# A conditioned transformer layer: the score stage of attention in a new order on TensorE

## The chip, the cores and the metric

The kernel runs on the 8 cores of one Trainium2 chip, one batch element on each core, with no exchange between cores. A core has TensorE (matrix products), VectorE, ScalarE, GpSimd and SyncE (transfers here). The metric is the device time of the slowest core in microseconds (us).

## The reference

x is (8, 256, 256). Each batch element gets one layer, and x is added once more around it. D is 256, there are 16 heads of 16, the hidden width is 1024, everything is float32.

```python
def _tc_rmsnorm(x, t, gw, gb, bw, bb):
    g = (t @ gw.T + gb)[:, None, :]
    b = (t @ bw.T + bb)[:, None, :]
    inv_rms = jax.lax.rsqrt(jnp.mean(x * x, axis=-1, keepdims=True) + EPS)
    return g * x * inv_rms + b
# attention: q, k, v = x @ Wq.T, x @ Wk.T, x @ Wv.T, split into 16 heads
attn = jnp.einsum('blhd,bmhd->bhlm', q, k) / scale      # scale = 4
p = jax.nn.softmax(attn, axis=-1)
o = jnp.einsum('bhlm,bmhd->blhd', p, v).reshape(B, L, D)   # then o @ Wo.T
def _swiglu(x, gate_w, hid_w, out_w):
    return jax.nn.silu(x @ gate_w.T) * (x @ hid_w.T) @ out_w.T
x = x + _attention(_tc_rmsnorm(x, t, g1w, g1b, b1w, b1b), Wq, Wk, Wv, Wo)
return x + _swiglu(_tc_rmsnorm(x, t, g2w, g2b, b2w, b2b), gate_w, hid_w, out_w)
# and around the layer: x + layer(x)
```

## The kernel before

Each core holds its 256 rows as 2 tiles of 128 rows. The order of the work is written out by hand for each engine; the engines meet through semaphores, each engine runs its own list strictly by that list, and a wait holds up all that stands behind it on its engine.

**The attention.** The 16 heads are handled four at a time in 4 steps. A step has four 32-row blocks j = 0 to 3, each with one head; a product takes the 64 rows that hold its block (`rows_of_two(j)`), so blocks 0 and 1 use rows 0 to 63 of the array and blocks 2 and 3 rows 64 to 127. The other block's rows are masked to zero in `q_part`. For every head TensorE does two things. `scores(n)` (L208, n = 4 x step + block) writes the scores with queries on the partitions, two products of 256 columns, for nothing but the row maxima: VectorE reads them from PSUM with a maximum along the row (L597). `scores_t` (L281) writes the transposed scores, keys on the partitions, in two halves m of the keys, each as a product with `k_hi` and one with `k_lo` (k in two rounded parts), and leaves the sum open. The maxima of four heads are turned by two transposes (`turn_maxima`, L262), VectorE adds them to the low part of q (`add_shift`, L604) and `shift_scores_t` (L291) subtracts them from the transposed scores, which closes the sum. `finish_scores_t` is: shift of m = 0, transposed scores of m = 1, shift of m = 1. The four blocks are two pairs, `PAIRS = ((0, 2), (1, 3))`, one block from each half of the array; after each pair ScalarE takes two exponentials from PSUM (L502). `probs_v` (L311) multiplies the probabilities by V; a column of ones beside V gives the sums of the softmax. The last step's is `last_probs_v` (L322). The normal scores have two banks in turn (`S_BANK`), so score n waits until the maximum of score n - 2 is read (`maxed`).

**Behind it.** VectorE normalises the first eight heads (`normalise(0)`), computes g and b of the second norm (`condition(1)`, L581 and L583), writes the norm's eps into the last column of the output projection's two banks (`place_eps`, L632), and normalises the rest (`normalise(1)`: s_pack L613, s_swap L620, reciprocal L624, o_norm L629). TensorE meanwhile adds x into the output projection's banks (`skip`, L328, which waits for eps), multiplies by Wo (`out_proj`, L332), and does fillers that keep its clock (`keep_clock`, L216). ScalarE copies the odd heads' sums (`odd_part`, L517), squares the rows (L465), the second norm follows, and the feed-forward (L341, L348 up; L375, L377 down).

**Weights of the feed-forward.** Each of the three is split into a rounded part on ScalarE (`split_hi`, L474, 128x2048 at once) and a rest on GpSimd (`split_lo`, L721). The third, OUT, is read from the first down tile on, which follows the fifth up tile.

## Time and profile before

| what | us |
|---|---|
| median of 3 runs (lowest, highest) | 67.14 (66.89, 67.2) |
| the profiled execution | 66.67 |
| its span on the slowest core, core 0 | 64.4 |
| spans of the 8 cores | 61.2 to 64.4 |
| mean granted clock, core 0 (cores 2, 4, 5: 1.000) | 0.968 |
| TensorE busy on core 0 | 55.5 (86%) |
| VectorE, ScalarE, GpSimd busy | 36.0, 30.2, 25.9 |

The profile is that of core 0. Times in the rows are us from the start of the span. A row of the order of time gives start, duration, engine, line, operation, the tile written and the tiles read, and how many instructions are merged in it; in brackets is the idle time of the engine ahead of it and what ended that. In the rows a float32 product counts as two instructions. `PE` is TensorE's matmul, `DVE` VectorE, `ACT` ScalarE, `POOL` GpSimd. A row of stages gives the stretch, its length, the busy time of each engine with the number of instructions, the granted clock, and the share and rate of the transfers.

### The profile page before, as it was taken

The page shows a single profiled execution, that of the slowest core. Times are in us where ns is not written, and L with a number is a line of the kernel's source. Part 1 is how long each engine was busy: PE and PEld are TensorE (multiplying, and loading weights), DVE is VectorE, ACT ScalarE, POOL GpSimd, SP SyncE. Part 2 cuts the span into 40 slices and gives each one's busy share as a digit, 9 for nine tenths or more (in the row PEclk, how much of TensorE's full clock was granted, in tenths as well). Part 3 has the DMA queues.
Part 4 walks back from the last instruction along what each step waited for, and adds up shares of the span by engine and source line. Part 5 has one row for each costly group of instructions (what it writes and reads, how often), then busy time and mean ns, then how long its engine had stood idle before and what let it go on. Part 6 is the DMA issues. An engine that isn't in the chain of part 4 may idle for free.

```text
span 64.4 us, 1411 instructions; the slowest of 8 cores (61.2 to 64.4 us)
## 1 busy us (share of the span) xinstructions
PE 55.5 (86%) x453; PEld 44.9 (70%) x453; DVE 36.0 (56%) x88; ACT 30.2 (47%) x61; POOL 25.9 (40%) x31
## 2 busy tenths in 40 slices
PE   3996079999999999996997459999999999999920
PEld 2672067867679677674583348768999999999910
DVE  1704530067687578646239999266409897674220
ACT  0713330847916799969299950446023322012020
POOL 1000400049999999999999507060000000000000
PEclk9999985699999999999999999999999999999997
DMA  0597999999960000000000000000000000000004
GB/s 0 127 191 233 275 333 305 336 336 315 294 252 10 0 0 5 0 0 5 10 0 0 0 0 0 0 0 0 0 10 0 0 0 0 0 10 0 0 4 158
DMA packets 2006, 5.17 MB, mean 80 GB/s; under 512 B 208, under 2 KB 1104, under 8 KB 1616
## 3 DMA queue, kind: packets, MB, share of 16 engines
q1 hardware_dynamic: 1712, 4.85, 25.4%
q10 hardware_dynamic: 288, 0.24, 1.5%
q8 instruction: 4, 0.07, 0.4%
q14 instruction: 2, 0.02, 0.1%
HBM read 4.83 MB, written 0.26 MB: 79 GB/s over the span
## 4 chain that ended last, share of the span: by engine, by line
PE 70%; DMA 7%; issue 7%; ACT 6%; DVE 3%; POOL 1%; DVEq 0%; ACTq 0%; POOLq 0%
PE bank L341 12%; PE bank L233 9%; DMA x_sb<-x 7%; PE bank L208 7%; PE bank L375 6%; PE bank L348 6%; PE bank L281 6%; PE bank L328 4%; PE bank L240 4%; PE bank L311 3%; PE bank L291 3%; PE bank L377 3%; PE bank L332 3%; PE bank L216 2%; PE bank L262 2%
## 5 line engine op out<-in xcount | busy, mean ns | idle before, releaser
L721 POOL TENSOR_TENSOR ffn_lo<-ffn_raw,ffn_hi 128x2048 fp32r<-128x2048 f32 x3 | 13.7, 4601 | 0.0
L597 DVE TENSOR_REDUCE maxima<-bank 128x2 f32<-128x512 f32 x16 | 10.3, 685 | 2.7 <-PE bank L208 2.7
L502 ACT ACTIVATE probs<-bank 128x512 f32<-128x512 f32 x16 | 8.5, 610 | 2.7 <-PE bank L291 2.7
L216 PE MATMUL bank<-const-bfloat16-1.0 128*128 128x256 bf16 x41 | 7.4, 348 | 1.1 <-PEq L754 1.1
L341 PE MATMUL bank<-h_hi,ffn_hi 128*128 128x256 f32 x32 | 8.1, 281 | 0.0
L565 ACT ACTIVATE silu<-bank 128x256 f32<-128x256 f32 x8 | 3.1, 385 | 10.7 <-PE bank L348 10.7
L341 PE MATMUL bank<-h_hi,ffn_lo 128*128 128x256 f32 x32 | 8.1, 279 | 0.0
L216 PEld LDWEIGHTS bank<-const-bfloat16-1.0 128*128 128x128 bf16 x41 | 4.9, 123 | 3.1 <-issue 1.5
L281 PE MATMUL bank<-q_part,k_hi 64*128 64x256 f32 x32 | 5.7, 311 | 0.7 <-ACT probs L502 0.5
L341 PEld LDWEIGHTS bank<-h_hi,ffn_hi 128*128 128x128 f32 x32 | 6.0, 188 | 0.2 <-issue 0.2
L341 PEld LDWEIGHTS bank<-h_hi,ffn_lo 128*128 128x128 f32 x32 | 6.0, 188 | 0.0
L233 PE MATMUL bank<-h_t,wqk_sb 128*128 128x256 f32 x16 | 5.6, 510 | 0.4 <-ACT h_t L528 0.4
L348 PE MATMUL bank<-h_lo,ffn_hi 128*128 128x256 f32 x32 | 5.8, 279 | 0.0
L474 ACT ACTIVATE ffn_hi<-ffn_raw 128x2048 fp32r<-128x2048 f32 x3 | 5.8, 1935 | 0.0
L685 DVE TENSOR_TENSOR act_hi<-bank,silu 128x256 fp32r<-128x256 f32 x8 | 3.4, 420 | 4.3 <-ACT silu L565 4.3
L208 PE MATMUL bank<-k_hi,q_part 64*128 64x256 f32 x32 | 5.7, 298 | 0.0
L291 PE MATMUL bank<-q_shift,k_shift 64*128 64x256 f32 x32 | 5.4, 303 | 0.0
L208 PEld LDWEIGHTS bank<-k_hi,q_part 64*128 64x128 f32 x32 | 4.4, 185 | 1.2 <-issue 1.2
L281 PE MATMUL bank<-q_part,k_lo 64*128 64x256 f32 x32 | 5.1, 278 | 0.0
L233 PEld LDWEIGHTS bank<-h_t,wqk_sb 128*128 128x128 f32 x16 | 4.0, 264 | 1.5 <-issue 0.6
L348 PEld LDWEIGHTS bank<-h_lo,ffn_hi 128*128 128x128 f32 x32 | 4.7, 188 | 0.0
L696 POOL TENSOR_TENSOR inv_rms<-mean_sq,minus_half 128x1 f32<-128x1 f32 (+1 forms) x3 | 1.8, 601 | 7.0 <-ACT act_squares L465 7.0
(87 smaller groups left out, 105.5 us busy)
## 6 DMA issues: line engine op xcount, KB each, us to landing
ffn_raw<-w_gate SPq DMA_DIRECT2D x1, 1024.0 KB, 8.9
ffn_raw<-w_hid SPq DMA_DIRECT2D x1, 1024.0 KB, 11.7
ffn_raw<-w_out SPq DMA_DIRECT2D x1, 1024.0 KB, 14.4
wqk_sb<-w_qk SPq DMA_DIRECT2D x2, 256.0 KB, 5.4
x_sb<-x SPq DMA_DIRECT2D x1, 256.0 KB, 4.6
wv_sb<-w_v SPq DMA_DIRECT2D x1, 256.0 KB, 6.0
wo_sb<-w_o SPq DMA_DIRECT2D x1, 256.0 KB, 13.8
y<-y_sb SPq DMA_DIRECT2D x2, 128.0 KB, 1.7
```

The source lines that it names most:

```text
L208: last = nc.tensor.matmul(out, w, m, start=(n == 0), stop=(n == len(passes) - 1))
L216: nc.tensor.matmul(bank[free_bank][:, 1, :], ones_k, ones_n, start=True, stop=True)
L233: last = nc.tensor.matmul(bank[QK_BANK[a][which]][:, 0, :], wqk_sb[a][:, k, half(which)], h_t[0][:, k, :], start=(k == 0), stop=(k == KT - 1))
L281: nc.tensor.matmul(bank[T_BANK[2 * pair + i]][:, m, :], k_part[a][rows_of_two(j), half(m)], q_part[a][e][j % 2][rows_of_two(j), :], start= ...
L291: last = nc.tensor.matmul(bank[T_BANK[2 * pair + i]][:, m, :], k_shift[a][e][j % 2][rows_of_two(j), half(m)], q_shift[a][e][rows_of_two(j) ...
L341: nc.tensor.matmul(bank[UP_BANK[m % len(UP_BANK)]][:, w - GATE, :], kept(w, w_part, KT)[:, k, half(m)], h2_hi[:, k, :], start=(k == 0 and ...
L348: last = nc.tensor.matmul(bank[UP_BANK[m % len(UP_BANK)]][:, w - GATE, :], kept(w, 0, KT)[:, k, half(m)], h2_lo[:, k, :], start=False, sto ...
L375: nc.tensor.matmul(bank[Y_BANK[t]][:, 0, :], act_hi[:, m, half(t)], w_part[:, m, :], start=False, stop=False)
L474: nc.scalar.activation(ffn_hi[w][:, :], ffn_raw[w][:, :], ACT.Copy).then_inc(ffn_hi_done[w], 1)
L502: e = nc.scalar.activation(probs[step % 2][:, j, :, :], bank[T_BANK[2 * pair + i]][:, :, :], ACT.Exp, scale=DH ** -0.5)
L597: nc.vector.reduce_max(maxima[e][:, :, j, SHIFT_ROW[e]:SHIFT_ROW[e] + 1], bank[S_BANK[n % 2]][:, :, :], AX.X) \
L721: nc.gpsimd.tensor_tensor(ffn_lo[w][:, :], ffn_raw[w][:, :], ffn_hi[w][:, :].bitcast(F32), ALU.subtract) \
```

## The change

The change reorders work and moves a few pieces to other places of their engines' lists. The mathematics is the same. On TensorE:

- Blocks are taken in the order `ORDER = (2, 0, 3, 1)`, and score n is written as two halves (`scores_half`). Score 2 gets bank 6; later scores alternate as before.
- `scores_and_scores_t` puts one product of a score and one product of transposed scores of the other half of the array by turns. Of a step, the transposed scores of m = 0 are shared with scores of the next step (first pair) or of the one after it (second pair).
- The turning of a step's maxima comes first, and the last halves of the step before it (`finish_scores_t(step - 1, 1)`) stand behind it.
- V is projected ahead of the first turning in three products of four, the last in step 0. Probabilities times V follow one step after their own step.

On VectorE one maximum of the next step is read ahead of `add_shift`; `condition(1)` stands ahead of the last `add_shift`; `place_eps` stands inside `normalise(0)`. On ScalarE each `split_hi` is two instructions of 1024 columns; those of the third weight stand behind `odd_part`; the Silu table load stands ahead of the first Silu; `place_v` is earlier and `parts(0)` is between the exponentials of step 2. On GpSimd `split_lo(OUT)` is last.

```diff
+ORDER = (2, 0, 3, 1)
-        S_BANK, T_BANK, V_BANK = (0, 1), (2, 3, 4, 5), 7
+        S_BANK, T_BANK, V_BANK = (0, 1, 6) + (0, 1) * 7, (2, 3, 4, 5), 7
+            def scores_half(n, t):
+                step, u = divmod(n, BLOCKS)
+                a, e = divmod(step, 2)
+                j = ORDER[u]
+                if t == 0:
+                    if u % 2 == 0:
+                        pe.wait_ge(q_part_ready[e], 2 * a + u // 2 + 1)
+                    if u == 0 and e == 0:
+                        pe.wait_ge(k_hi_ready[a], 1)
+                    if n == 3 or n == 4:
+                        pe.wait_ge(maxed, n - 2)
+                    elif n > 4:
+                        pe.wait_ge(maxed, n - 1)
...
+            def free_t_banks(step, pair):
+                n = 2 * step + pair
+                if pair == 0 and step % 2 == 0:
+                    pe.wait_ge(k_lo_ready, step // 2 + 1)
+                if n >= 2:
+                    pe.wait_ge(exp_done, n - 1)
...
+            def scores_and_scores_t(low, high, step, pair):
+                free_t_banks(step, pair)
+                for t, k_part in enumerate((k_hi, k_lo)):
+                    if low is not None:
+                        scores_half(low, t)
+                    score_t(step, pair, 0, 1, k_part)
+                for t, k_part in enumerate((k_hi, k_lo)):
+                    if high is not None:
+                        scores_half(high, t)
+                    score_t(step, pair, 0, 0, k_part)
...
             scores(0)
             scores(1)
+            scores(2)
             project_qk(1, 1, k_done)
-            scores(2)
             scores(3)
+            project_v(0, 0)
+            project_v(0, 1)
+            scores(4)
+            project_v(1, 0)
             for step in range(STEPS):
                 nxt = BLOCKS * (step + 1)
                 more = step + 1 < STEPS
-                scores_t(step, 0, 0)
+                turn_maxima(step)
+                if step > 0:
+                    finish_scores_t(step - 1, 1)
+                scores_and_scores_t(nxt + 1 if more else None, nxt + 2 if more else None, step, 0)
                 if step == 0:
-                    for k in range(KT):
-                        project_v(0, k)
-                turn_maxima(step)
-                if more:
-                    scores(nxt)
-                    scores(nxt + 1)
-
-                if step < KT:
-                    project_v(1, step)
-                else:
-                    probs_v(step - 2)
+                    project_v(1, 1)
                 finish_scores_t(step, 0)
                 if more:
-                    scores(nxt + 2)
                     scores(nxt + 3)
-                scores_t(step, 1, 0)
-                finish_scores_t(step, 1)
+                if 0 < step < STEPS - 1:
+                    probs_v(step - 1)
+                scores_and_scores_t(None, nxt + BLOCKS if step + 2 < STEPS else None, step, 1)
+            finish_scores_t(STEPS - 1, 1)
             probs_v(STEPS - 2)
...
             for step in range(STEPS):
+                nxt = BLOCKS * (step + 1)
+                if step + 1 < STEPS:
+                    row_max(nxt)
+                else:
+                    condition(1)
                 add_shift(step)
...
             normalise(0)
-            condition(1)
-
-            for t in range(TT):
-                place_eps(t)
             normalise(1)
```

TensorE at the start of step 2 before (`bank6` holds the turned maxima, banks 0 and 1 the scores, banks 2 to 5 the transposed scores, bank 7 the output of the attention):

```order
L262 MATMUL bank6<-const_sb,maxima0 128x128 [waits maxed]
L262 MATMUL bank6<-const_sb,maxima0 128x128
L208 MATMUL bank0<-k_hi1,q_part110 128x256 [waits q_part_ready1,maxed]
L208 MATMUL bank0<-k_hi1,q_part110 128x256
L208 MATMUL bank1<-k_hi1,q_part111 128x256 [waits q_part_ready1,maxed]
L208 MATMUL bank1<-k_hi1,q_part111 128x256
L311 MATMUL bank7<-probs0,v_aug 32x256 [waits exp_done,v_placed]
L311 MATMUL bank7<-probs0,v_aug 32x256 x7
L291 MATMUL bank2<-q_shift10,k_shift100 128x256 [waits k_shift_ready,shift_added]
L291 MATMUL bank3<-q_shift10,k_shift100 128x256
```

TensorE at the same place now, from the end of the last halves of step 1 on:

```order
L322 MATMUL bank4<-q_shift01,k_shift011 128x256
L322 MATMUL bank5<-q_shift01,k_shift011 128x256
L260 MATMUL bank0<-k_hi1,q_part110 128x256 [waits k_lo_ready,exp_done,maxed]
L293 MATMUL bank3<-q_part100,k_hi1 128x256
L260 MATMUL bank0<-k_hi1,q_part110 128x256
L293 MATMUL bank3<-q_part100,k_lo1 128x256
L260 MATMUL bank1<-k_hi1,q_part111 128x256 [waits q_part_ready1,maxed]
L293 MATMUL bank2<-q_part100,k_hi1 128x256
L260 MATMUL bank1<-k_hi1,q_part111 128x256
L293 MATMUL bank2<-q_part100,k_lo1 128x256
L322 MATMUL bank2<-q_shift10,k_shift100 128x256 [waits k_shift_ready,shift_added]
```

Four scores in a row behind the turning have become two scores, each with a transposed score beside it; the probabilities times V no longer stand between them and the shifts.

VectorE from the last shift to the normalisation of the second half, before:

```order
L604 SCALAR_TENSOR_TENSOR q_shift<-q_lo,const_sb,bank 128x256 [waits max_turned,q_lo_ready]
L613 SCALAR_TENSOR_TENSOR s_pack<-bank,const_sb,s_part 128x128 [waits parts_ready,pv_done]
L613 SCALAR_TENSOR_TENSOR s_pack<-bank,const_sb,s_part 128x128 [waits pv_done]
L616 SCALAR_TENSOR_TENSOR o_pack<-bank,const_sb,o_part 128x256
L620 STREAM_SHUFFLE s_swap<-s_pack 128x128 [waits s_packed] x2
L624 RECIPROCAL s_inv<-s_swap 128x128 [waits swapped] x2
L629 TENSOR_TENSOR o_norm<-o_pack,s_inv 128x128 [waits inverted,o_packed] x2
L581 TENSOR_TENSOR cond_product<-cond_sb 128x260 [waits cond_loaded0,cond_loaded1]
L583 TENSOR_REDUCE gb<-cond_product 128x4 [waits gb_product]
L632 MEMSET bank 128x1 x2
L613 SCALAR_TENSOR_TENSOR s_pack<-bank,const_sb,s_part 128x128 [waits parts_ready,pv_done]
```

VectorE in the same stretch now:

```order
L614 TENSOR_TENSOR cond_product<-cond_sb 128x260 [waits cond_loaded0,cond_loaded1]
L616 TENSOR_REDUCE gb<-cond_product 128x4 [waits gb_product]
L637 SCALAR_TENSOR_TENSOR q_shift<-q_lo,const_sb,bank 128x256 [waits max_turned,q_lo_ready]
L646 SCALAR_TENSOR_TENSOR s_pack<-bank,const_sb,s_part 128x128 [waits parts_ready,pv_done]
L646 SCALAR_TENSOR_TENSOR s_pack<-bank,const_sb,s_part 128x128 [waits pv_done]
L649 SCALAR_TENSOR_TENSOR o_pack<-bank,const_sb,o_part 128x256
L653 STREAM_SHUFFLE s_swap<-s_pack 128x128 [waits s_packed] x2
L670 MEMSET bank 128x1 [waits o_packed]
L670 MEMSET bank 128x1
L662 RECIPROCAL s_inv<-s_swap 128x128 [waits swapped] x2
L667 TENSOR_TENSOR o_norm<-o_pack,s_inv 128x128 [waits inverted,o_packed] x2
L646 SCALAR_TENSOR_TENSOR s_pack<-bank,const_sb,s_part 128x128 [waits parts_ready,pv_done]
```

The product and the sum of g and b have moved ahead of the last shift, and the two writes of eps ahead of the two reciprocals.

## Rows read from the trace of the kernel before

**Rows 1.** Stages of core 0: two steps, then the end of the attention.

```profile
21.54:25.71 4.17, 4.04 (x39) 3.10 (x37) 2.97 (x5) 4.17 (x8) 4.17 (x4) 1.00 0.01 2
25.71:30.63 4.92, 4.38 (x52) 3.19 (x51) 2.97 (x5) 4.41 (x7) 4.92 (x2) 1.00 0.01 2
...
35.13:37.85 2.72, 1.08 (x33) 0.85 (x33) 2.62 (x10) 2.08 (x4) 1.23 (x1) 1.00 0.00 0
```

**Rows 2.** Order of time on TensorE, up to behind the first turning.

```profile
13.61 0.73 PE L208 MATMUL bank<-k_hi,q_part 64*128 64x256 f32 x4
14.27 1.13 PE L233 MATMUL bank<-h_t,wqk_sb 128*128 128x256 f32 x4
15.33 0.79 PE L208 MATMUL bank<-k_hi,q_part 64*128 64x256 f32 x4
...
17.39 0.40 PE L262 MATMUL bank<-const_sb,maxima 128*128 128x128 f32 x2
17.72 0.74 PE L208 MATMUL bank<-k_hi,q_part 64*128 64x256 f32 x4
```

**Rows 3.** Order of time on TensorE in the third step.

```profile
26.74 1.07 PE L311 MATMUL bank<-probs,v_aug 128*32 128x256 f32 x16
27.74 0.39 PE L291 MATMUL bank<-q_shift,k_shift 64*128 64x256 f32 x2
...
28.31 0.28 PE L208 MATMUL bank<-k_hi,q_part 64*128 64x256 f32 x1
28.32 0.38 PE L281 MATMUL bank<-q_part,k_hi 64*128 64x256 f32 x1
28.43 0.28 PE L208 MATMUL bank<-k_hi,q_part 64*128 64x256 f32 x1
```

**Rows 4.** Order of time on TensorE at the end of the attention and behind it.

```profile
35.13 1.08 PE L322 MATMUL bank<-probs,v_aug 128*32 128x128 f32 x32 [0.36 <-ACT probs L502]
37.85 1.10 PE L328 MATMUL bank<-x_sb,const_sb 128*128 128x256 f32 x4 [1.63 <-DVE bank L632]
...
40.51 1.04 PE L332 MATMUL bank<-wo_sb,o_norm 128*128 128x256 f32 x4
```

**Rows 5.** Order of time on VectorE.

```profile
17.98 0.48 DVE L604 SCALAR_TENSOR_TENSOR q_shift<-q_lo,const_sb,bank 128x256 fp32r<-128x256 f32 x1 [0.75 <-PE bank L262]
18.38 1.28 DVE L597 TENSOR_REDUCE maxima<-bank 128x2 f32<-128x512 f32 x2
...
36.68 0.42 DVE L581 TENSOR_TENSOR cond_product<-cond_sb 128x260 f32<-128x260 f32 x1
...
37.57 0.35 DVE L613 SCALAR_TENSOR_TENSOR s_pack<-bank,const_sb,s_part 128x128 f32<-128x128 f32 x1
...
37.83 0.35 DVE L613 SCALAR_TENSOR_TENSOR s_pack<-bank,const_sb,s_part 128x128 f32<-128x128 f32 x1
...
40.45 0.29 DVE L629 TENSOR_TENSOR o_norm<-o_pack,s_inv 128x128 f32<-128x128 f32 x1 [0.17 <-DVE s_inv L624]
```

**Rows 6.** Order of time on ScalarE.

```profile
28.97 2.07 ACT L502 ACTIVATE probs<-bank 128x512 f32<-128x512 f32 x4 [0.51 <-PE bank L291]
...
35.74 1.28 ACT L549 ACT_TABLE_LOAD   x1
...
41.20 0.39 ACT L465 ACTIVATE act_squares<-bank 128x257 f32<-128x257 f32 x1 [2.56 <-PE bank L332]
...
47.76 0.38 ACT L565 ACTIVATE silu<-bank 128x256 f32<-128x256 f32 x1 [2.85 <-PE bank L348]
```

**Rows 7.** The page's costliest groups: busy, mean ns of one, idle before.

```profile
L721 POOL TENSOR_TENSOR ffn_lo<-ffn_raw,ffn_hi 128x2048 fp32r<-128x2048 f32 x3 | 13.7, 4601 | 0.0
...
L474 ACT ACTIVATE ffn_hi<-ffn_raw 128x2048 fp32r<-128x2048 f32 x3 | 5.8, 1935 | 0.0
```

**Rows 8.** Order of time on GpSimd: the second norm's reciprocal roots.

```profile
41.82 1.06 POOL L696 TENSOR_TENSOR inv_rms<-mean_sq,minus_half 128x1 f32<-128x1 f32 x2 [1.76 <-ACT act_squares L465]
```

More of the change, by code:

```diff
@@ L590, in row_max @@
             def row_max(n):
-                step, j = divmod(n, BLOCKS)
-                e = step % 2
-                if j == 0 and step >= 2:
+                step, u = divmod(n, BLOCKS)
+                e, j = step % 2, ORDER[u]
+                if u == 0 and step >= 2:
                     dve.wait_ge(max_turned, step - 1)
                 dve.wait_ge(scores_done, n + 1)
-                nc.vector.reduce_max(maxima[e][:, :, j, SHIFT_ROW[e]:SHIFT_ROW[e] + 1], bank[S_BANK[n % 2]][:, :, :], AX.X) \
+                nc.vector.reduce_max(maxima[e][:, :, j, SHIFT_ROW[e]:SHIFT_ROW[e] + 1], bank[S_BANK[n]][:, :, :], AX.X) \
                     .then_inc(maxed, 1)
@@ L621, in normalise @@
                         .then_inc(swapped, 1)
+                if a == 0:
+                    dve.wait_ge(o_packed, 1)
+                    for t in range(TT):
+                        place_eps(t)
                 for t in range(TT):
@@ L750, in _ @@
                 invert_rms(1, t, t + 1)
+            split_lo(OUT)
 def build_program(arrays):
```

65 lines of the change are left out of this document (30 added, 35 removed).

## The prediction

> **What bounds the kernel now.** I read the view of the cores first, to know which core and clock the page shows; then the chain of work that ended last, to see what sets the end; then the stages cut at the four turnings of the maxima; then the instructions in order of time on each engine. The chain runs on TensorE for 70% of the span. The reader is to see in the stages that TensorE is the busy engine of the attention (4.04 of 4.17 us, then 4.38 of 4.92) and that one stretch is different: between 35.13 and 37.85 TensorE works 1.08 us of 2.72 [rows 1]. There its next product, the skip of x into the output projection's bank, waits 1.63 us for VectorE's write of eps into that bank (helper place_eps) [rows 4]. VectorE is late because it normalises the first half, forms the second norm's g and b, and only then writes eps. So two things can give time: a shorter attention, and this wait.
>
> **The units.** A 64-row product of 256 columns starts 0.12 us after the one before it in the same half of the array (28.31, 28.43), and the two halves work side by side: at 28.31 a score (L208, rows 64 to 127) and at 28.32 a transposed score (L281, rows 0 to 63) start together, although four score products stand ahead of the second in the program [rows 3]. I call 0.117 us a slot. Four scores of one half alone take 0.66 us up to the next full-width product (13.61 to 14.27) where four slots are 0.47, so leaving the halves costs 0.20; coming back costs 0.10 (27.74 to 28.31 is 0.57 for four slots) [rows 2, 3]. A turning is 0.34 (17.39 to 17.72), probabilities times V 1.00 (26.74 to 27.74). Two full-width products of the projection take 1.06 (14.27 to 15.33), and I count V's alike, 0.53 each, as they have the same shape [rows 2, 3]. A row maximum is 0.64, adding the shift 0.40 of VectorE, with 0.15 to 0.2 from a product's end to it and 0.1 back [rows 5]. Two exponentials take 0.97 (four in 2.07, pipelined) [rows 6].
>
> The Trainium skill's TensorEngine Tiling (Array Packing), section Key Properties, says that changing the tiling mode drains the array. The trace agrees, with the 0.20 above. It speaks against this change: V's products are now in three places instead of one run and two singles, and the stretch before the first turning leaves the halves twice more; both are in my sum by the row.
>
> The Trainium skill's TensorE: Matmul & The Clock Gate, section The mechanism, says that matmuls keep program order in start and end. The rows disagree (28.32 against 28.31, above). By the page the changed kernel's three blocks of lone transposed scores (two of one half, then two of the other) would be a slot longer each, 0.35 in all; I go by the rows.
>
> **The attention, walked through in the new order** (times on the clock of rows 2).
> - Up to the first turning: scores 0, 1, 2 are four slots, because score 1 sits in the other half: 0.67, as the four products before. Projection 1.06, score 3 0.5 (two slots and both switches), two V products 1.06, score 4 0.5, one V product 0.6. From 13.61 the first turning comes at 18.0; before it was 17.39. That is 0.6 lost, but three of the four V products are done.
> - Step 0: turning 0.34, four slots shared by scores 5, 6 and the first transposed scores 0.67, the last V product 0.63, first half finished 0.57: 20.2. Then score 7, and the turning waits for its maximum. On VectorE: shift until 18.95, maximum 5 to 19.6, 6 to 20.25, 7 from 20.75, when score 7 is there, to 21.4. Second turning 21.5; before 21.54 [rows 1]. The lost 0.6 is back, and all of V is done.
> - Step 1: turning 0.34, the four slots put behind it 0.57, shared slots 0.47, finish 0.47: 23.35. Score 11 waits for maximum 9 (ends 23.6) and starts at 23.7: 0.43; probabilities times V 1.0; then 0.77 for four slots with both switches. Third turning 25.9; before 25.71. But one block of probabilities times V is already behind it, four slots are not.
> - Step 2: 0.34, 0.57, 0.47, 0.47: 27.75. Score 15 waits for maximum 13 (28.0): starts 28.1, 0.43, then 1.0, then two slots with switches 0.5. Fourth turning 30.05; before 30.63.
> - Step 3: 0.34 and 0.57, then exponentials of step 2's second pair from 31.25 to 32.2; g and b (0.89, 36.68 to 37.57 [rows 5]) now lie on VectorE ahead of the shift, from 29.4 to 30.3, while the turning ends at about 30.6, so they are hidden; if maximum 15 came 0.3 later they would not be. The shift is ready at 31.15, as TensorE gets there; 31.7. The second pair waits for the exponentials (32.35), six slots, 0.20: 33.2; probabilities times V 1.0 and two fillers 0.3: the last product block starts at 34.55. Its exponentials end at about 34.3, so it is TensorE's own work that sets it.
>
> Before it started at 35.13 [rows 4], so this walk gives 0.6. It has no stalls of which I know no cause, and the trace has some: 0.51 idle ahead of the exponentials at 28.97 of which a start 0.1 after the product would explain only a fifth [rows 6]. I take 0.35 of the 0.6 as lost to such things, so 0.25 of gain; bounds 0.8 (the walk, and a stall of the old order gone) and minus 0.6 (each step's two waits for a maximum 0.2 to 0.3 longer).
>
> **The end of the attention.** In the new order eps is written after the first half's shuffles. VectorE starts that half once the last shift is added, near 31, and needs some 1.3 us to the write: 32.5, three us before it is wanted. So the 1.63 us wait goes. What is late next: TensorE does skip, projection, skip, each 0.86 to 0.89 (three from 37.85 to 40.51 [rows 4]), then the second tile of the last projection 0.43 later. VectorE needs 2.91 from the start of the second s_pack to the end of o_norm (37.83 to 40.74 [rows 5]) and now starts it at once, 0.1 after the last product. If TensorE ends the attention at 35.95 (36.2 minus 0.25), its own work brings it to the last projection at 39.05, VectorE lets it start at about 39.15. Before it was 40.95. The tail gives 1.8 minus the 0.25 already counted, 1.55.
>
> **The other moves.** ScalarE: the third weight's split (1.94 [rows 7]) leaves the attention and stands between o_odd and the first square. o_odd ends about 36.7, the split 38.65; the square is wanted 0.69 after the projection at 38.6 (41.20 against 40.51 [rows 4, 6]), so 39.3: hidden with 0.6 to spare. Its cover is TensorE's skips. The Silu table load (1.28) leaves the place ahead of o_odd and stands ahead of the first Silu, where ScalarE idles 2.85 [rows 6]: hidden, 1.3 left. The two halves of a split cost an instruction more and let exponentials in between; no gain beyond the walk. GpSimd: the third split (4.6 [rows 7]) starts after the second reciprocal root, which ended at 42.88 [rows 8], and ends at 47.5, before even the first Silu (47.76); its reader comes four tiles later. Cost nothing; without that slack each us would count.
>
> **Sum.** 0.25 + 1.55 = 1.8, plus about 0.1 for the late exponentials' stall that may not recur: 1.9. The profiled execution took 66.67 us with a span of 64.4 (2.3 around it, unchanged): 64.8. The median of the runs shown is 67.14, 0.47 above it; on that scale I predict **65.2 us**. Bounds: 0.8 + 1.55 and a little from the stalls is 2.8, giving 64.3; minus 0.6 + 1.55 is 0.95, giving 66.2.
>
> **Rivals.**
> 1. The maxima bind. VectorE's four maxima and shift are 2.96 us a step (2.97 in both stages of rows 1) and in the new order scores 7, 11 and 15 wait for a maximum just read. If each handover costs 0.2 to 0.3 more, the attention gets 0.6 longer and only the wait's 1.55 comes: 66.2. For: VectorE already idled 0.4 to 0.8 for scores. Against: those waits have slack in step 2 by the walk.
> 2. More than the walk: the shared slots also take away waits between steps (before, TensorE idled 4.92 - 4.38 = 0.54 us in the third stage [rows 1]) and the stalls go with them, 0.9 more than forecast: 64.3.
> 3. ScalarE's queue: if o_odd comes 1 us late, the split of the third weight pushes the square by 0.4: 65.6. For: the split now has one chance to fit. Against: 0.6 of slack.
> 4. Slower than before. A score closes its sum at once and a transposed score leaves its open, and the new order changes half at every product. If such a change cost what leaving the halves costs, 0.2, the shared blocks (seven changes in each of three long ones, three in each of three short ones, 30) would add 30 x 0.20 = 6 us, less the forecast 1.9: 71.2. It decides from 0.06 a change on. For: no row shows these two kinds alternating by program order. Against: 28.31 and 28.32 start together, one of each kind.
> 5. The change does less than it says: the array overlapped halves by itself, so the new order of scores is worth nothing and eps alone moves: 67.14 - 1.55 = 65.6, within my range.
>
> **How the numbers follow.** The forecast's own range, 64.7 to 65.8, holds rival 5, together 0.58. Rival 1 0.20, rival 2 0.10, rival 3 0.04, rival 4 0.05, and 0.03 for several of them cancelling the gain. Faster or slower by less than 0.5%, 0.34 us, is what a measurement of this kernel can't tell from no change. Faster 0.90, same 0.05, slower 0.05. The range for 8 in 10 goes from 64.2 to 66.4.
>
> **What would show it.** Right: no wait of TensorE's skip for VectorE after the last probabilities times V, and the last projection released by VectorE's o_norm or TensorE itself within 0.2 us; turnings near 18.0, 21.5, 25.9 and 30.05 after a first score at 13.61; scores and transposed scores starting together; square and first Silu released by TensorE as before. Wrong: fourth turning later than 30.9 (rival 1), a square whose idle time is nil behind the split (rival 3), neighbours of different half more than 0.12 apart (rival 4), or a dip of the granted clock within the attention, for which the trace gives no sign.

## The result, and the profile after

The changed kernel took 75.03 us (median of 4 runs, 74.64 to 75.29), the kernel before 67.17 beside it (66.89 to 67.36): 1.129 times as long, 95% interval 1.116 to 1.142. The forecast was 65.2 with a range to 66.4. It was wrong in its sign: the kernel is slower by 13%. The executions of a program fall into a faster and a slower state; a ratio and its interval, here and below, use the fast ones alone, a median is that of all, and "no interval" means that too few were fast. The profiled execution took 75.29 us; its page is of core 5.

The page of the kernel after: the header, the granted clock in 40 slices of 1.8 us, and two of the costliest groups (columns as in [rows 7]).

```profile
span 73.0 us, 1417 instructions; the slowest of 8 cores (67.7 to 73.0 us)
...
PEclk9999555599999999999559999975558999999998
...
L225 PE MATMUL bank<-const_sb,x_scaled 128*128 128x128 f32 x8 | 2.1, 388 | 7.6 <-DVE x_scaled L606 4.2
...
L322 PE MATMUL bank<-q_shift,k_shift 64*128 64x256 f32 x32 | 5.5, 331 | 1.8 <-DVE q_shift L637 1.8
```

Two waits of TensorE are new: 4.2 us for x_scaled, 1.8 us for the last shift. Behind each of them, and only there (besides the projections at the start), the granted clock reads 5, its lower level of 1.2 GHz.

Behind the second wait, the first 16 products of the feed-forward's up stage in the chain of work that ended last (start, duration, what):

```profile
51.76 3.41 PE bank L372 x16
```

The cause is visible when VectorE and GpSimd are read side by side. The kernel after in order of time, VectorE:

```profile
30.44 2.70 DVE L614 TENSOR_TENSOR cond_product<-cond_sb 128x260 f32<-128x260 f32 x1
...
33.59 0.47 DVE L637 SCALAR_TENSOR_TENSOR q_shift<-q_lo,const_sb,bank 128x256 fp32r<-128x256 f32 x1
...
44.74 4.51 DVE L606 TENSOR_SCALAR x_scaled<-x,inv_rms 128x256 f32<-128x256 f32 x1 [0.28 <-POOL inv_rms L735]
```

and GpSimd:

```profile
23.76 9.10 POOL L760 TENSOR_TENSOR ffn_lo<-ffn_raw,ffn_hi 128x2048 fp32r<-128x2048 f32 x2
...
43.44 1.20 POOL L735 TENSOR_TENSOR inv_rms<-mean_sq,minus_half 128x1 f32<-128x1 f32 x2 [1.56 <-ACT act_squares L494]
44.60 4.50 POOL L760 TENSOR_TENSOR ffn_lo<-ffn_raw,ffn_hi 128x2048 fp32r<-128x2048 f32 x1
```

The product of `condition(1)`, 0.42 us in [rows 5], takes 2.70 here. It starts inside GpSimd's second split and ends at 33.14, 0.28 after the split's end at 32.86. The scaling of x takes 4.51, starts 0.14 after the third split's start and ends at 49.25, 0.15 after its end at 49.10. In the kernel before, VectorE's instructions of these two kinds stand at the splits' end or behind it:

```profile
22.70 13.66 POOL L721 TENSOR_TENSOR ffn_lo<-ffn_raw,ffn_hi 128x2048 fp32r<-128x2048 f32 x3
...
36.22 0.55 DVE L629 TENSOR_TENSOR o_norm<-o_pack,s_inv 128x128 f32<-128x128 f32 x2
...
42.99 0.35 DVE L573 TENSOR_SCALAR x_scaled<-x,inv_rms 128x256 f32<-128x256 f32 x1 [0.34 <-POOL inv_rms L696]
```

The third split ends at 36.36. The first o_norm starts 0.14 ahead of that and is not held to any extent that shows; the condition product follows at 36.68 [rows 5], and the scaling at 42.99, when GpSimd has nothing left to split.

TensorE, in order of time (a score is two products, so the "four scores in a row" told of above are four products of two scores):

```profile
27.92 0.28 PE L260 MATMUL bank<-k_hi,q_part 64*128 64x256 f32 x1
27.92 0.28 PE L293 MATMUL bank<-q_part,k_hi 64*128 64x256 f32 x1
...
34.20 0.39 PE L322 MATMUL bank<-q_shift,k_shift 64*128 64x256 f32 x2 [1.76 <-DVE q_shift L637]
...
36.18 1.93 PE L342 MATMUL bank<-probs,v_aug 128*32 128x256 f32 x16
...
38.42 1.08 PE L353 MATMUL bank<-probs,v_aug 128*32 128x128 f32 x32
39.43 1.13 PE L359 MATMUL bank<-x_sb,const_sb 128*128 128x256 f32 x4
...
42.13 1.23 PE L363 MATMUL bank<-wo_sb,o_norm 128*128 128x256 f32 x4
...
49.39 0.66 PE L225 MATMUL bank<-const_sb,x_scaled 128*128 128x128 f32 x2 [4.24 <-DVE x_scaled L606]
```

The skip at 39.43 no longer waits for the write of eps (1.63 in [rows 4]). Probabilities times V at 36.18 take 1.93 where they took 1.07 [rows 3], by the lower clock. In the stages (columns of [rows 1]; the first holds the shift's wait, the second that of x_scaled) the mean clock is 0.77 and 0.88, where the stages shown in [rows 1] have 1.00:

```profile
31.10:38.42 7.32, 5.56 (x54) 3.47 (x52) 6.37 (x16) 4.03 (x9) 1.76 (x1) 0.77 0.01 2
39.43:51.40 11.97, 7.73 (x43) 6.19 (x39) 9.39 (x15) 5.53 (x12) 6.89 (x6) 0.88 0.00 0
```

The two spans differ by 8.6 us: each is that of its slowest core. Taken apart at TensorE's own marks: the first score starts 1.32 later (14.93 against 13.61; in the kernels below, which don't differ there, it lies between 12.8 and 14.6, so that part varies by core and execution). From the first score to the last probabilities times V 23.49 against 21.52 us: 1.97 lost. From there to the last projection 3.71 against 5.38: 1.67 given back, by the eps wait. From the last projection to the end 30.87 against 23.89: 6.98 lost.

### The profile page after: what moved, and what is told of

Read it like the earlier page. It is cut to its first block, busy times and chain, and to the rows that moved or that the text cites. A ratio compares the mean times of both kernels' runs of the same rounds, so it can differ in the third digit from the quotient of the medians.

```text
span 73.0 us, 1417 instructions; the slowest of 8 cores (67.7 to 73.0 us)
## 1 busy us (share of the span) xinstructions
PE 58.9 (81%) x453; PEld 47.3 (65%) x453; DVE 42.7 (59%) x88; ACT 31.2 (43%) x64; POOL 25.9 (36%) x31
## 4 chain that ended last, share of the span: by engine, by line
PE 66%; DVE 14%; DMA 7%; issue 4%; ACT 3%; POOL 2%; DVEq 0%; POOLq 0%; ACTq 0%
PE bank L372 12%; PE bank L235 8%; DMA x_sb<-x 7%; DVE x_scaled L606 6%; PE bank L379 5%; PE bank L260 5%; PE bank L406 5%; PE bank L359 5%; PE bank L342 4%; DVE cond_product L614 4%; PE bank L293 4%; PE bank L242 3%; PE bank L322 3%; DVE maxima L630 3%; PE bank L408 3%
## 5 line engine op out<-in xcount | busy, mean ns | idle before, releaser
L372 PE MATMUL bank<-h_hi,ffn_hi 128*128 128x256 f32 x32 | 9.8, 324 | 0.0
L372 PE MATMUL bank<-h_hi,ffn_lo 128*128 128x256 f32 x32 | 9.5, 313 | 0.0
L225 PE MATMUL bank<-const_sb,x_scaled 128*128 128x128 f32 x8 | 2.1, 388 | 7.6 <-DVE x_scaled L606 4.2
L372 PEld LDWEIGHTS bank<-h_hi,ffn_hi 128*128 128x128 f32 x32 | 7.2, 225 | 0.1
L372 PEld LDWEIGHTS bank<-h_hi,ffn_lo 128*128 128x128 f32 x32 | 7.2, 224 | 0.1
L225 PEld LDWEIGHTS bank<-const_sb,x_scaled 128*128 128x128 f32 x8 | 1.2, 193 | 8.1 <-issue 8.0
L293 PE MATMUL bank<-q_part,k_hi 64*128 64x256 f32 x32 | 6.3, 315 | 0.0
L504 ACT ACTIVATE ffn_hi<-ffn_raw 128x1024 fp32r<-128x1024 f32 x6 | 6.1, 1059 | 0.0
L293 PE MATMUL bank<-q_part,k_lo 64*128 64x256 f32 x32 | 5.9, 294 | 0.0
L322 PEld LDWEIGHTS bank<-q_shift,k_shift 64*128 64x128 f32 x32 | 3.5, 202 | 2.8 <-issue 2.8
## 6 DMA issues: line engine op xcount, KB each, us to landing
ffn_raw<-w_out SPq DMA_DIRECT2D x1, 1024.0 KB, 14.6
```

The lines of the kernel that those rows point to most:

```text
L293: nc.tensor.matmul(bank[T_BANK[2 * pair + i]][:, m, :], k_part[a][rows_of_two(j), half(m)], q_part[a][e][j % 2][rows_of_two(j), :], start= ...
L322: last = nc.tensor.matmul(bank[T_BANK[2 * pair + i]][:, m, :], k_shift[a][e][j % 2][rows_of_two(j), half(m)], q_shift[a][e][rows_of_two(j) ...
L372: nc.tensor.matmul(bank[UP_BANK[m % len(UP_BANK)]][:, w - GATE, :], kept(w, w_part, KT)[:, k, half(m)], h2_hi[:, k, :], start=(k == 0 and ...
L504: nc.scalar.activation(ffn_hi[w][:, cols], ffn_raw[w][:, cols], ACT.Copy).then_inc(ffn_hi_done[w], 1)
```

## The experiments

Theory L: an instruction of VectorE that takes two inputs from SBUF, or scales from SBUF to SBUF, stands still while GpSimd splits a weight. The change moved one of VectorE's instructions into a split (the condition) and one split onto an instruction of VectorE (x_scaled), and the clock's loss follows from the two waits. The rivals: the new order on TensorE costs by itself; ScalarE's late split; the clock falls for a reason of its own.

### Each of the two moves alone, on the kernel before

**e9**: only the third weight's splits late.

```diff
             exps(1, 1)
-            split_hi(OUT)
             exps(2, 0)
...
             odd_part()
+            split_hi(OUT)
...
             split_lo(HID)
-            split_lo(OUT)
             finish_first_half()
...
                 invert_rms(1, t, t + 1)
+            split_lo(OUT)
```

> The kernel before with one part of the change alone: the third weight's split behind odd_part on ScalarE and last on GpSimd. Theory L: x_scaled of the second norm takes 4.5 us instead of 0.35, the clock halves in TensorE's wait of 4.2 and the up stage begins at half speed: 67.2 + 4.2 + 1.5 = 72.9 us, less up to 0.5 for exponentials that no longer wait behind ScalarE's split. If the collision needed the new order of the scores: 67.

Measured: 72.68 us (72.19 to 77.32) against 67.35, ratio 1.081 (1.067 to 1.094). Order of time, core 2:

```profile
41.74 4.50 POOL L721 TENSOR_TENSOR ffn_lo<-ffn_raw,ffn_hi 128x2048 fp32r<-128x2048 f32 x1
...
41.88 4.50 DVE L573 TENSOR_SCALAR x_scaled<-x,inv_rms 128x256 f32<-128x256 f32 x1 [0.34 <-POOL inv_rms L696]
...
46.53 0.66 PE L223 MATMUL bank<-const_sb,x_scaled 128*128 128x128 f32 x2 [4.12 <-DVE x_scaled L573]
```

The whole pattern of the second norm comes with this move, and 5.3 us, without any of the new order on TensorE.

**e10**: only `condition(1)` ahead of the last `add_shift`.

```diff
             for step in range(STEPS):
+                if step + 1 == STEPS:
+                    condition(1)
                 add_shift(step)
...
             normalise(0)
-            condition(1)
```

> The kernel before with another part alone: condition(1) ahead of the last add_shift, GpSimd in the middle of its second split with the third right behind. Theory L, and as e4 showed without a gap between two GpSimd instructions: cond_product starts near 30.2 and ends only with GpSimd's third split at 36.4, about 6.2 us; TensorE's shift of step 3 waits some 4.8 us, the clock halves: 67.2 + 4.8 + 1.5 = 73.5 us, less 0.9 for the earlier eps. If VectorE got its turn at the end of the second split (31.9), 68 to 69.

Measured: 73.27 us (72.42 to 74.38) against 67.35; no interval could be formed, but the lowest run is 5 us above the median of before. Core 1:

```profile
23.41 13.56 POOL L722 TENSOR_TENSOR ffn_lo<-ffn_raw,ffn_hi 128x2048 fp32r<-128x2048 f32 x3
...
30.96 6.29 DVE L581 TENSOR_TENSOR cond_product<-cond_sb 128x260 f32<-128x260 f32 x1
...
38.32 0.58 PE L291 MATMUL bank<-q_shift,k_shift 64*128 64x256 f32 x2 [5.33 <-DVE q_shift L604]
```

With three splits in a row the product of 0.42 us takes 6.29. It starts in the second split and stays out through the third as well: it doesn't get in where one split ends and the next starts.

### Is it the port, the place or the size?

**e1**: in the kernel after, x is scaled from its PSUM bank instead of its SBUF copy.

```diff
-            scale_rows(1, x1[:, 1, :])
+            scale_rows(1, x1_bank(1)[:, 0:D])
```

> The changed kernel with one operand moved: VectorE's x_scaled of the second norm reads the rows from the output projection's PSUM bank instead of from x1 in SBUF. Theory L (VectorE and GpSimd exclude each other: some VectorE operations with all their inputs in SBUF cannot start until the GpSimd operation under way has ended): x_scaled falls from 4.51 us to under 0.6 although GpSimd's third split starts at the same time, TensorE's 4.24 us wait for it goes, the clock no longer halves in the up stage (first 16 products 1.96 instead of 3.41), total near 75.0 - 4.1 - 1.5 = 69.4 us. Theory B (the two share bandwidth, each is slowed in proportion): x_scaled is still slowed to several times 0.35, since its output goes to SBUF. Theory C (TensorE's clock is the cause, the waits follow from it): x_scaled stays at 4.5.

Measured: 69.44 us (69.21 to 70.05) against 66.52, ratio 1.044 (1.028 to 1.061): slower than before, and 5.6 us less than the kernel after. Core 0:

```profile
44.08 4.57 POOL L760 TENSOR_TENSOR ffn_lo<-ffn_raw,ffn_hi 128x2048 fp32r<-128x2048 f32 x1
...
44.22 0.48 DVE L606 TENSOR_SCALAR x_scaled<-bank,inv_rms 128x256 f32<-128x256 f32 x1 [0.28 <-POOL inv_rms L735]
...
46.46 2.79 DVE L718 TENSOR_TENSOR h_lo<-h_t,h_hi 128x256 fp32r<-128x256 f32 x2
```

This tells theory L from the rivals set down beside it: the same split is running, the result goes to the same place, only the source is another, and 4.51 becomes 0.48. ScalarE's late split stands where it stood in the kernel after, so the wait isn't its doing. The next instruction with two SBUF inputs, h_lo (0.76 for both), now meets the same split and takes 2.79; TensorE waits 1.0 us for it, which the expectation didn't hold, so that its sum came out to a few hundredths is in part luck.

**e3**: in the kernel after, `condition(1)` between `normalise(0)` and `normalise(1)`, where it stood before.

```diff
-                else:
-                    condition(1)
                 add_shift(step)
...
             normalise(0)
+            condition(1)
             normalise(1)
```

> The changed kernel with condition(1) between normalise(0) and normalise(1) as before, eps still early. GpSimd has ended its second split by then. Theory L: cond_product falls from 2.70 us to 0.42, the last shift's 1.76 us wait of TensorE goes and with it the halved clock over the last probabilities times V (1.86 back to 1.0): about 75.0 - 1.8 - 1.5 = 71.7; x_scaled still 4.5. Theory B: the same wait goes too, since VectorE's time with GpSimd busy is left out; Theory C: no change beyond 0.3 us.

Measured: 71.62 us (70.58 to 74.0) against 66.52, ratio 1.079 (1.052 to 1.106). Core 1:

```profile
34.38 0.42 DVE L614 TENSOR_TENSOR cond_product<-cond_sb 128x260 f32<-128x260 f32 x1
```

With the second split over, the product is back at 0.42 and the shift's wait gone; x_scaled still takes 4.50, and its wait is untouched.

**e4**: in the kernel after, the third weight's splits early again (ScalarE's two halves around `exps(2, 0)`, GpSimd's directly behind the second).

```diff
             exps(1, 1)
+            split_hi(OUT, 0)
             exps(2, 0)
+            split_hi(OUT, 1)
...
             odd_part()
-            split_hi(OUT, 0)
-            split_hi(OUT, 1)
...
             split_lo(HID)
+            split_lo(OUT)
             finish_first_half()
...
-            split_lo(OUT)
```

> The changed kernel with the third weight's split back in the attention on ScalarE (its two halves around the first exponentials of step 2) and third on GpSimd as before, so that GpSimd is idle at the second norm. condition(1) stays ahead of the last shift. Theory L: x_scaled 0.35, the 4.24 wait and the halved clock behind it go: 75.0 - 4.2 - 1.6 = 69.2; cond_product still waits for the second split's end, about 2.7. If eps and the second half's normalisation were hurt by GpSimd's third split (until about 37), it would be more. Theory B: both VectorE operations ahead of 37 slow down a little, x_scaled is full speed.

Measured: 73.06 us (72.35 to 73.91) against 66.52, ratio 1.091 (1.064 to 1.119): a miss of 3.9. I had expected the condition to be held as in the kernel after, until the end of the split it falls into. Core 3:

```profile
23.40 13.57 POOL L760 TENSOR_TENSOR ffn_lo<-ffn_raw,ffn_hi 128x2048 fp32r<-128x2048 f32 x3
...
29.99 7.26 DVE L614 TENSOR_TENSOR cond_product<-cond_sb 128x260 f32<-128x260 f32 x1
```

It was held to the end of the whole row of splits. x_scaled was free, but what it gave went to the first place. So putting either move back alone, as e3 and e4 do, leaves the kernel slower than before.

**e11**: in the kernel after, each GpSimd split as four instructions of 512 columns (their readers wait for all four).

```diff
-                nc.gpsimd.tensor_tensor(ffn_lo[w][:, :], ...)
+                for c in range(4):
+                    cols = slice(512 * c, 512 * c + 512)
+                    nc.gpsimd.tensor_tensor(ffn_lo[w][:, cols], ...)
```

> The changed kernel with each of GpSimd's three splits in four instructions of 512 columns, about 1.15 us each. If VectorE gets its turn whenever a GpSimd instruction ends: cond_product and x_scaled take at most 1.3 us more than alone, 75.0 - 1.0 - 3.2 - 1.5 = about 69.5. If GpSimd keeps VectorE out as long as its next instruction is ready, both stay at about 2.7 and 4.5, and the time at 75.

Measured: 71.29 us (71.22 to 71.4) against 67.35, ratio 1.062 (1.045 to 1.079), between the two answers. Core 0:

```profile
22.95 9.94 POOL L762 TENSOR_TENSOR ffn_lo<-ffn_raw,ffn_hi 128x512 fp32r<-128x512 f32 x8
...
29.34 3.83 DVE L614 TENSOR_TENSOR cond_product<-cond_sb 128x260 f32<-128x260 f32 x1
...
46.02 5.21 POOL L762 TENSOR_TENSOR ffn_lo<-ffn_raw,ffn_hi 128x512 fp32r<-128x512 f32 x4
...
46.16 1.27 DVE L606 TENSOR_SCALAR x_scaled<-x,inv_rms 128x256 f32<-128x256 f32 x1 [0.60 <-POOL inv_rms L735]
...
48.51 1.28 POOL L762 TENSOR_TENSOR ffn_lo<-ffn_raw,ffn_hi 128x512 fp32r<-128x512 f32 x1
49.20 0.89 DVE L718 TENSOR_TENSOR h_lo<-h_t,h_hi 128x256 fp32r<-128x256 f32 x1
49.76 1.47 POOL L762 TENSOR_TENSOR ffn_lo<-ffn_raw,ffn_hi 128x512 fp32r<-128x512 f32 x1
50.00 1.50 DVE L718 TENSOR_TENSOR h_lo<-h_t,h_hi 128x256 fp32r<-128x256 f32 x1
```

(The last four rows show the third and fourth piece of the third split and the two h_lo one by one.)

The scaling gets its turn after one piece (1.27 us). The condition's product doesn't: it meets a piece at 29.34, stays out through two more, and ends 0.28 after the last of the row (32.89). h_lo also has two SBUF inputs, yet its first instruction gets its turn at the end of the piece that it meets: it ends at 50.09, 0.3 after that piece, and the next piece takes 1.47 instead of 1.28. The second h_lo is held by that last piece and ends 0.3 after its end at 51.23. All 8 cores show the same. So pieces cure the scaling, help h_lo in part, and do nothing for the product.

### The clock's share

**e2**: in the kernel after, 50 filler products instead of 14 in the second norm, so that TensorE is busy through most of the wait.

```diff
-CLOCK_START, CLOCK_TURN, CLOCK_EXP, CLOCK_NORM = 22, 3, 2, 14
+CLOCK_START, CLOCK_TURN, CLOCK_EXP, CLOCK_NORM = 22, 3, 2, 50
```

> The changed kernel with 36 more fillers ahead of the second turning (CLOCK_NORM 50 instead of 14), 0.12 us each, which fill the 4.24 us in which TensorE waits for x_scaled. Theory L: x_scaled stays 4.5 us and the turning still waits for it, but the up stage runs at the full clock: 1.5 to 1.7 us less, 73.4. Theory C: x_scaled itself gets short, 69 or less. It prices the part of the loss that the halved clock behind the wait is.

Measured: 71.76 us (71.43 to 72.91) against 66.52, ratio 1.075 (1.065 to 1.085). The page's clock row and the chain:

```profile
PEclk9999955999999999999559999999999999999999
```

```profile
49.41 1.96 PE bank L372 x16
```

x_scaled is held as long as before (4.51), yet the first 16 products of the up stage take 1.96 instead of 3.41. From the end of x_scaled to the end of the span it is 21.1 us (47.99 to 69.1) instead of 23.7 (49.25 to 73.0): the clock behind the second wait was worth 2.6 us by the profiles and 3.6 by the ratios (1.129 - 1.075 of 67.2). I had allowed 1.6.

### The parts that had been forecast

**e6**: the new order of TensorE, maxima and banks alone; eps, condition and table load at their old places, the third weight early (the edit in part).

```diff
-                if a == 0:
-
-                    dve.wait_ge(o_packed, 1)
-                    for t in range(TT):
-                        place_eps(t)
...
             normalise(0)
+            condition(1)
+            for t in range(TT):
+                place_eps(t)
             normalise(1)
```

> Only TensorE's new order, with the maxima and the banks that belong to it and the exponentials' list of the changed kernel; eps, condition(1), the Silu table load and the third split stand where they stood before. The walk gives 0.25 us less than before by the attention alone, 66.9, bounds 66.3 to 67.7; the wait for eps of about 1.6 us stays. Rival: the shared slots are worth more than 0.8 us, 66.3 or less; other rival: they cost, above 67.5.

Measured: 67.16 us (66.53 to 68.03) against 67.36 (66.02 to 69.63), no interval; no difference that these runs can tell. Core 0:

```profile
32.55 0.39 PE L293 MATMUL bank<-q_part,k_hi 64*128 64x256 f32 x2 [0.91 <-ACT probs L532]
...
34.62 2.00 DVE L662 TENSOR_TENSOR o_norm<-o_pack,s_inv 128x128 f32<-128x128 f32 x2
...
37.69 1.10 PE L359 MATMUL bank<-x_sb,const_sb 128*128 128x256 f32 x4 [1.69 <-DVE bank L665]
```

The attention is 0.12 shorter from the first score to the last probabilities times V (21.40 against 21.52), and the wait for eps stands. Two things keep the order's gain from showing. TensorE waits 0.91 for exponentials that stand behind ScalarE's third split (0.52 in e3 and e8, where that split or half of it is later). And o_norm of the first half is held, 2.00 instead of 0.55, until GpSimd's third split ends at 36.26; eps stands behind it on VectorE's list, so an earlier end of TensorE's work could not have brought it forward.

**e7**: the kernel before with eps inside `normalise(0)` and `condition(1)` behind `normalise(1)`.

```diff
+                if a == 0:
+                    dve.wait_ge(o_packed, 1)
+                    for t in range(TT):
+                        place_eps(t)
...
             normalise(0)
-            condition(1)
-
-            for t in range(TT):
-                place_eps(t)
             normalise(1)
+            condition(1)
```

> The kernel before with only VectorE's end of the attention changed: eps written inside normalise(0), ahead of the reciprocals, and condition(1) behind normalise(1). TensorE's order is the old one. The 1.63 us wait for eps goes; VectorE starts the second half 0.9 us earlier, at 36.6 instead of 37.57, so the last projection can start 0.95 earlier: 67.17 - 0.95 = 66.2 us. If the whole 1.63 came it would be 65.5; if VectorE's end is what counts and something else holds it, 67.1.

Measured: 66.78 us (65.67 to 66.97) against 67.36, no interval. Core 1:

```profile
36.93 1.13 PE L328 MATMUL bank<-x_sb,const_sb 128*128 128x256 f32 x4
...
40.17 1.35 PE L332 MATMUL bank<-wo_sb,o_norm 128*128 128x256 f32 x4 [0.39 <-POOL o_norm L733]
```

The skip doesn't wait; the last projection starts 1.16 earlier from the first score (25.74 against 26.90), not 1.6, as o_norm is next. The median fell 0.6, less than the lowest and highest of either kernel lie apart.

**e5**: e4 with `condition(1)` behind `normalise(1)`, so both places are mended.

```diff
-                else:
-                    condition(1)
...
             normalise(1)
+            condition(1)
```

> The changed kernel without its two collisions: the third weight's split as in e4, and condition(1) behind normalise(1), where VectorE idles about 1 us for the squares and GpSimd is idle. The order of TensorE and the early eps stay. If the walk of the prediction was right but for the two collisions, this gives its number, 65.2 us (64.5 to 66): last probabilities times V about 0.3 us earlier than before, no wait for eps, last projection 1.5 to 1.9 earlier. Rival: a third loss is hidden behind the two, then it stays above 67.

Measured: 65.82 us (65.19 to 68.52) against 67.36, no interval; within the 64.5 to 66 expected. Core 7:

```profile
22.74 13.64 POOL L759 TENSOR_TENSOR ffn_lo<-ffn_raw,ffn_hi 128x2048 fp32r<-128x2048 f32 x3
...
34.84 1.89 DVE L667 TENSOR_TENSOR o_norm<-o_pack,s_inv 128x128 f32<-128x128 f32 x2
```

A third place: in the shorter attention the first half's o_norm (0.55 alone) starts before the third split ends at 36.38 and is held too.

**e8**: e5, and the third weight split by GpSimd in two halves, the first behind the other splits, the second after the norm's last h_lo (edit against e5; `split_lo_half` takes 1024 columns, and the first down tile waits for both).

```diff
-            exps(1, 1)
             split_hi(OUT, 0)
+            exps(1, 1)
             exps(2, 0)
-            split_hi(OUT, 1)
...
             odd_part()
+            split_hi(OUT, 1)
...
-            split_lo(OUT)
+            split_lo_half(OUT, 0)
...
+            pool.wait_ge(h2_lo_ready[0], 1)
+            split_lo_half(OUT, 1)
```

> e5 with one more collision taken out. In e5 VectorE's o_norm of the first half took 1.89 us for two (0.55 before), from 34.84 to the end of GpSimd's third split. Here GpSimd does only the first 1024 columns of the third weight before the end of the attention (done by 34.2) and the rest after VectorE's last h_lo; ScalarE splits the two parts ahead of exps(1, 1) and behind odd_part. Theory L: o_norm 0.55, the second half's s_pack right after the last probabilities times V, the last projection 1.0 to 1.2 earlier than in e5; GpSimd's last part fits between h_lo and the first act_lo, so nothing else is held up: 65.8 - 1.1 = 64.7 us. Rival: the second part runs into act_lo and takes back up to 1 us: 65.5 or more.

Measured: **65.35 us (64.66 to 65.61) against 67.35, ratio 0.970 (0.952 to 0.988)**: faster than the kernel before, though the interval leaves open whether by 2%, and far faster than the kernel after. It is 0.65 above the 64.7 expected. Core 1, whose granted clock reads 9 in all 40 slices:

```profile
32.46 2.39 POOL L765 TENSOR_TENSOR ffn_lo<-ffn_raw,ffn_hi 128x1024 fp32r<-128x1024 f32 x1
...
34.85 0.55 DVE L667 TENSOR_TENSOR o_norm<-o_pack,s_inv 128x128 f32<-128x128 f32 x2
...
41.93 0.35 DVE L606 TENSOR_SCALAR x_scaled<-x,inv_rms 128x256 f32<-128x256 f32 x1 [0.28 <-POOL inv_rms L734]
...
45.02 2.40 POOL L765 TENSOR_TENSOR ffn_lo<-ffn_raw,ffn_hi 128x1024 fp32r<-128x1024 f32 x1 [3.19 <-DVE h_lo L717]
```

GpSimd does the same work in the same total time, at two places where VectorE has nothing of the two kinds to do; none of VectorE's instructions is held on this core (on six others the first o_norm still meets the end of the half split and takes 0.39 to 0.46, for 0.23 here). Against e5 the last projection starts 0.8 earlier from the first score (24.80 against 25.60), where 1.0 to 1.2 was expected, and the second half of the split ends at 47.42 without holding anything. From the end of x_scaled (42.28) to the end of the span it is 21.1 us, as in e2.

## Why the prediction was wrong

**The step that failed: other engines' moves "cost nothing".** The prediction said that "g and b (0.89 ...) now lie on VectorE ahead of the shift ... so they are hidden". That was worked out from VectorE's and TensorE's rows with the durations of [rows 5], and took for granted that an instruction lasts as long at its new place. There it took 2.70 for 0.42. It said of GpSimd's third split "Cost nothing; without that slack each us would count", looking only for who waits for the split, not for who runs beside it. By its own numbers the split would start at 42.88, and the scaling stood at 42.99 in the trace. That was 4.2 us. No rival held a collision of VectorE and GpSimd, and so none reached this time; the slower rival was on TensorE. The sum of what was missed, on core 5: the shift's wait 1.76 and the slower products right behind it some 0.6 (23.49 against e8's 21.09 from the first score to the last probabilities times V, 2.40 in all), the wait for x_scaled 4.24, the clock behind it 2.6. That is 9.2, against the 9.68 between the medians of the kernel after and e8, which also differ in where the third weight is split.

The rows that should have warned stood in the trace of before: all three splits ran from 22.70 to 36.36, and the three instructions concerned stood at their end or behind it (o_norm at 36.22, the condition at 36.68, x_scaled at 42.99). An instruction that is moved is to be laid against what the *other* engines do at the new time, also those that it has no semaphore with.

The Trainium skill's SBUF — State Buffer, section Who interferes with whom, says that VectorE and GpSimd share one pair of ports as an exclusive lock, which VectorE needs for an instruction with two SBUF inputs beside a GpSimd instruction that reads SBUF, or for tensor_scalar and copies in a two-port mode; whoever issues second is fully blocked. The runs agree (x_scaled 4.51 from SBUF and 0.48 from PSUM beside the same split), and row maxima and the shift, with one tensor in SBUF or PSUM only, kept their 0.69 and 0.47. By that rule, both of the change's moves would have been priced before any run: 4.2 for x_scaled, and up to the splits' end for the condition. I didn't draw on it. The same page says that whoever issues first has the pair for the whole instruction. The scaling and h_lo in e11 agree, as each gets in when the piece that it met ends; the condition's product doesn't, held through a whole row in e4, e10 and e11 (7.26 and 6.29 us, and 3.83 beside pieces of 1.28), so for it the measurement decides.

**The clock.** The prediction gave a dip of the granted clock within the attention as a sign of being wrong, "for which the trace gives no sign", but put no price on it. A wait of TensorE has two prices: its length, and the products behind it at the lower level.

**The walk through the attention: the size about right, its source mostly another.** Forecast from the first score: turnings at 4.39, 7.89, 12.29 and 16.44 us. Kernel after: 4.19, 7.72, 12.04, 16.17. e8: 4.18, 7.71, 12.04, 16.23. Every one is 0.17 to 0.27 early, against a walk that had no stalls in it. From the fourth turning to the last probabilities times V the walk had 4.50; e8 takes 4.86 and e6 5.26, so the last step gives that back. Over the whole attention e8 needs 21.09 against 21.52 before: 0.43 of gain for 0.25 forecast. But the new order is the smaller part of it. With the third weight's splits early, the old order takes 21.52 and the new one 21.40 (e6) and 21.41 (e5); with them late, the old order takes 21.20 (e9) and the new one 21.03 (e3). So the order gives 0.1 to 0.2, and the splits' later place 0.3 to 0.4, on one core of one execution each. The rows say which engine's split it is: in the last step TensorE waits for ScalarE's exponentials 0.91 in e6 and 0.52 in e3, and in the old order's third step 0.54 in the kernel before and 0.19 in e9. The forecast had given ScalarE's move no gain of its own. That the total came near the forecast is thus in part luck.

**Eps: right where nothing else binds.** No wait of the skip at 39.43. "What is late next" was VectorE's o_norm by the forecast: in e7 the last projection waits 0.39 for GpSimd's half of o_norm. In e8 it starts 2.10 earlier from the first score (24.80 against 26.90) where 1.8 had been forecast.

**ScalarE: hidden as forecast, by 0.48 for the square.** The square waits for the projection, not the split, and the table load is over before the first Silu (in e8, without the waits, 1.34 ahead of it, where 1.3 was forecast). ScalarE after:

```profile
40.35 1.99 ACT L504 ACTIVATE ffn_hi<-ffn_raw 128x1024 fp32r<-128x1024 f32 x2
42.82 0.39 ACT L494 ACTIVATE act_squares<-bank 128x257 f32<-128x257 f32 x1 [0.48 <-PE bank L363]
...
50.97 1.28 ACT L592 ACT_TABLE_LOAD   x1
```

**The rivals.** Rival 1 (the maxima bind): no; the second turning waits 0.48 for its maximum, but the turnings are not late. Rival 2 (the shared slots give more than the walk): no; the order alone gives 0.1 to 0.2. Rival 3: no. Rival 4 (a price for each change of half): no; a score and a transposed score start together at 27.92, and the next two at 28.03 and 28.04. Rival 5 (the order is worth nothing): nearly so, as 0.1 to 0.2 is less than the times can tell.

**What stays open.** Why the condition's product doesn't get in between two GpSimd instructions, while h_lo and the scaling do, is shown as behaviour, not explained. The product reads one of its two inputs again for each of four rows, and h_lo doesn't; no run parts that from other differences. Of e10's 5.9 us the wait is 5.33; from the first score to the last probabilities times V it takes 28.59 against 21.52, so 1.7 more lie in the products behind the wait (probabilities times V 1.93 instead of 1.07), and part of the sum comes back by the earlier eps. No filler run measures that clock share by itself.

## What to carry to other kernels

Before moving work on VectorE or GpSimd, lay the two engines' rows over each other at the new times: a long GpSimd operation on SBUF stopped VectorE's instructions with two SBUF inputs and its scaling from SBUF to SBUF until it ended, though no semaphore joins them. Long GpSimd work belongs where VectorE reads PSUM (as its row maxima do), shuffles or takes reciprocals, or behind a wait for VectorE's last such instruction, as in e8; where one instruction is in the way, a PSUM source can free it. Cutting GpSimd's work into pieces without a pause is no sure cure: it freed the scaling and one h_lo, and not the condition's product. Price every new wait of TensorE twice, for its length and for the products behind it at half the clock.

## What the runs showed of the hardware

The instructions that were held, and what released them (us; "alone" is the duration where no split runs):

| instruction, kernel | start | end | alone | GpSimd's row ends |
|---|---|---|---|---|
| cond_product, after | 30.44 | 33.14 | 0.42 | 32.86 |
| cond_product, e4 | 29.99 | 37.25 | 0.42 | 36.97 |
| cond_product, e10 | 30.96 | 37.25 | 0.42 | 36.97 |
| cond_product, e11 | 29.34 | 33.17 | 0.42 | 32.89 |
| x_scaled, after | 44.74 | 49.25 | 0.35 | 49.10 |
| x_scaled, e9 | 41.88 | 46.38 | 0.35 | 46.24 |
| x_scaled, e11 | 46.16 | 47.43 | 0.35 | 51.23 |
| first h_lo, e11 | 49.20 | 50.09 | 0.42 | 51.23 |
| second h_lo, e11 | 50.00 | 51.50 | 0.42 | 51.23 |

The condition's product ends 0.28 after the whole row of GpSimd's, however it is cut; h_lo ends 0.3 after the one piece that it met, and a scaling 0.15 after the one instruction that it met. Not held beside a split, in the kernel before: row maxima and the shift (0.69 and 0.48), the shuffle (0.30 beside the third split and behind it), and the two reciprocals (1.76 beside it, 1.75 behind it). GpSimd loses nothing while it holds VectorE out (4.50 and 4.57 us a split beside a held instruction, 4.60 in [rows 7]), but the piece in front of which h_lo got its turn took 1.47 us for 1.28. And the lower clock outlives the wait that brought it: 3.41 us for 16 products that take 1.96 at the full one.
